# A graph network kernel: the edge mask added by TensorE, two heads' maxima in one VectorE instruction

## The chip, the cores and the metric

The kernel runs on one core of one Trainium2 chip. The metric is the device time of one execution in microseconds (us), as the median over several runs. A profiled execution adds a trace: every instruction of every engine with its start and its duration in nanoseconds (ns), and who released whom. The engines are TensorE (PE in the rows; its weight loads are PEld), VectorE (DVE), ScalarE (ACT), GpSimd (POOL) and SyncE (SP, which issues transfers).

## What is computed

Four graph layers are applied to 3,125 nodes with 50,000 edges; the edges are sorted by their target node (`dst`). Layers 0 and 3 are attention layers. For each edge they build a message (gathered source row plus target row, weighted by a small matrix product of edge features, then a vector product with the edge's direction), a logit for each head (4 heads in layer 0, 8 in layer 3) and a value, and then take a softmax over the edges of each target. Cut to what matters:

```python
a    = ...                                    # (edges, heads): the logits
amax = jax.ops.segment_max(a, dst, num_segments=n)
ex   = jnp.exp(a - amax[dst])
den  = jax.ops.segment_sum(ex, dst, num_segments=n)
agg  = jax.ops.segment_sum(ex / den[dst] * h, dst, num_segments=n)   # h: the values
```

Layers 1 and 2 have no attention and no maximum.

## The kernel before, in words

The nodes are cut into 25 blocks of 125 targets (`PB`, `NB`). The edges are padded into 220 groups (`NG`) of 256 edges (`GE`), so that each group's targets lie in one block. `attention_edges` runs once for layer 0 and once for layer 3, each a loop over the 220 groups. It is a software pipeline written by hand: each engine has its own program, a list of stages, and each stage works on an older group than the one that enters. On VectorE, one step of the loop (one group enters) is, in this order, with the lag of the group in brackets:

`tensor` (2), `locate` (6), `argue` (5), `add` (6), `logits` (3), `weight` (5), `maxima` (4), `second_product` (3, layer 0 alone), `one_hot` (0).

On TensorE in layer 3: `front` (1), `turn_first` (2), `maxima` (4), `more_maxima` (4), `edge_weights` (1), `dense` (2), `fetch` (4), `turn_logits` (3), `total` (5). In layer 0: `turn_second` (4), `front` (1), `maxima` (4), `turn_first` (2), `values` (4), `edge_weights` (1), `dense` (2), `fetch` (4), `turn_logits` (3), `total` (5). Each queue is worked off strictly in that order; six steps (`DEEP`) are unrolled into the body of a hardware loop.

The online softmax keeps a running maximum for each target and head (`mrun`). For each group the maximum of each target's edges is needed, with targets on the partitions:

- TensorE's `turn_logits` (L1424) turns the group's logits, split in three bfloat16 parts, into rows; ScalarE copies them to `log_t` (`rows_of_logits`, L1573).
- TensorE's `maxima` and `more_maxima` spread them: `spread_pairs` (L1475) multiplies `log_t` with a selecting matrix, so that all 125 partitions hold the logits of one head over the 256 edges, 125x256. Two heads fill one PSUM bank, a pair. The banks are those of `p_w`, `p_dst` and the two of `p_t`, so pair 0 shares its bank with the edge weights (L1376) and pairs 2 and 3 (layer 3 alone) share theirs with the turned tensor product (L1383), which ScalarE copies out first (L1545, `evac_first`). In layer 3, `more_maxima` therefore waits for that copy, and `edge_weights` waits until the maxima of pairs 0 and 1 are taken.
- `off` holds, for each target and edge, 0 where the edge belongs to the target and -1e30 elsewhere. ScalarE makes it from the turned one-hot matrix (L1538).
- VectorE's `maxima` (L1784) takes for each head one `tensor_tensor_reduce`: it adds `off` to the head's 256 columns, writes the sums to `junk` and the largest to a column of `mx`. Each shows in the trace as two instructions, CUSTOM_DVE_ANT_0 and the read of its accumulator. Then L1792, L1795 and L1798 renew the running maximum, and TensorE's `fetch` (L1488) hands it to the edges.

VectorE's `tensor` (L1699 first in layer 0, L1709 in layer 3; last L1673) needs the edge weights; its end lets `maxima` on TensorE start, and `turn_first`. VectorE's `argue` (L1804) needs the fetched maxima and ScalarE's `rows_of_logits` of a later group. At the head of `maxima` VectorE loads the number of the block into a register.

Of the kernel before, what the change touches and what calls it, by code (L numbers as in the profile page):

```python
# [19 lines left out]
PB, NB = 125, 25  # L20
# [1132 lines left out]
def attention_edges(k, tag, heads, keys, head_w, acc):  # L1153
# [10 lines left out]
    with k.phase(tag), nc.Block() as block:  # L1164
# [22 lines left out]
        off = [k.sb(f"off_block{s}", [PB, 2, 128]) for s in range(DEEP)]  # L1187
        junk = k.sb("junk", [PB, heads, GE])
# [154 lines left out]
        def _(pe):  # L1343
# [19 lines left out]
            def edge_weights(at):  # L1363
# [6 lines left out]
                if past(g, 3):  # L1370
                    pe.wait_ge(maxed, g * heads - 3 * heads + 4)
# [15 lines left out]
            def turn_first(at):  # L1387
                g, s, r = at
                pe.wait_ge(tensored, g * S1 + S1)
                if first:  # L1390
                    if past(g, 2):
                        pe.wait_ge(evac2, g - 1)
                elif past(g, 3):
                    pe.wait_ge(maxed, (g - 2) * heads)
                pe.sem_inc(pe_gate, 1)
                turn(ten[0], turned1)
# [58 lines left out]
            def maxima(at):  # L1455

                g, s, r = at
                pe.wait_ge(rowed, g + 1)

                pe.wait_ge(tensored, later(g, 3) * S1)  # L1460
                pe.sem_inc(pe_gate, 1)
                spread_pairs(0, 2)

            def more_maxima(at):

                g, s, r = at
                if not first:
                    pe.wait_ge(evac1, later(g, 3))
                    pe.sem_inc(pe_gate, 1)
                    spread_pairs(2, PAIRS)  # L1470

            def spread_pairs(lo, hi):
                for n in range(lo, hi):
                    for h in range(2):
                        last = pe.matmul(pair_bank[n][0:PB, h * GE:h * GE + GE],  # L1475
                                         select[:, 2 * n + h, :], log_t[:], start=True, stop=True,
# [43 lines left out]
        def _(act):  # L1520
# [3 lines left out]
            def front(at):  # L1524
# [11 lines left out]
                if past(g, DEEP):  # L1536
                    act.wait_ge(maxed, (g - DEEP + 1) * heads)
# [66 lines left out]
        def _(dve):  # L1604
# [167 lines left out]
            def maxima(at):  # L1772
# [3 lines left out]
                if past(g, 1):  # L1776
                    dve.wait_ge(maxed, g * heads)
                o = off[s][:].rearrange("p u e -> p (u e)")
                for n in range(heads):
                    if n % 2 == 0:  # L1780
                        dve.wait_ge(spread, g * PAIRS + n // 2 + 1)
                        dve.sem_inc(dve_gate, 1)
                    h = n % 2 * GE
                    dve.tensor_tensor_reduce(junk[:, n, :], pair_bank[n // 2][0:PB, h:h + GE], o, 1.0,  # L1784
                                             -BIG, ALU.add, ALU.max, mx[:, n:n + 1]).then_inc(maxed, 1)
                dve.wait_ge(maxed, g * heads + heads)
# [852 lines left out]
```

## Time and profile before

| what | value |
|---|---|
| median of 3 runs | 9832.48 us (9814.05 to 9838.8) |
| the profiled execution, its own time | 9837.26 us |
| its span, first to last instruction | 9835.2 us |
| mean granted TensorE clock | 0.777 of full speed |
| TensorE matmul / weight load busy | 81% / 69% |
| VectorE busy | 71% |
| ScalarE busy | 35% |
| GpSimd busy | 52% |
| L1784, as the page lists it | 3 groups of 880, 338.5, 336.0 and 319.7 us busy |

Busy shares are averages over seven stages with different limits; matmuls overlap in TensorE's pipeline, so its busy time is not a measure of its peak. The granted clock is the share of full speed that the chip gave TensorE: it is either whole (2.4 GHz) or half (1.2 GHz) at any moment. The span lies 2.1 us under the execution's own time. The costliest groups say little by themselves: what an instruction is worth is read from the loop in which it stands, from the wait that ends last there.

### The profile page before, as it was taken

How to read it: one execution, taken by the hardware profiler on the slowest of the kernel's cores; microseconds unless marked ns; L12 is line 12 of the kernel's file. 1: busy time of each engine (PE TensorE's matmuls, PEld its weight loads, DVE VectorE, ACT ScalarE, POOL GpSimd, SP SyncE). 2: the span in 40 equal slices, each digit the busy share in tenths (PEclk: the TensorE clock that was granted, in tenths of full speed). 3: DMA queues.
4: the chain of work that ended last, by engine and by line, in shares of the span. 5: the costliest groups of instructions: out<-in, count | busy, mean ns of one | idle time of the engine just before them, and what ended most of it. 6: DMA issues, size and time to landing. Idle time of an engine off the chain costs nothing. (4 is left out here: it accounts for less than half of the span.)

```text
span 9835.2 us, 194154 instructions
## 1 busy us (share of the span) xinstructions
PE 7938.3 (81%) x41668; PEld 6769.0 (69%) x41668; DVE 6972.3 (71%) x28099; ACT 3491.1 (35%) x10365; POOL 5149.8 (52%) x6658
## 2 busy tenths in 40 slices
PE   0306888888888888999989997788788888888886
PEld 0205777777777776777767776677677777777775
DVE  4306888888888886666667775566788888888883
ACT  0002222222222222555556664688322222222222
POOL 6877777777764442444324442344555555555540
PEclk9998777777777776999989997555566666666665
DMA  5332222222221111222212221111222222222220
GB/s 197 78 60 45 45 45 45 45 45 45 45 37 32 31 31 19 53 54 54 49 42 57 57 57 28 46 48 47 47 42 41 41 41 41 41 42 41 41 36 9
DMA packets 684780, 468.51 MB, mean 48 GB/s; under 512 B 312707, under 2 KB 641592, under 8 KB 684003
## 3 DMA queue, kind: packets, MB, share of 16 engines
q0 software_dynamic: 256000, 249.17, 13.6%
q1 hardware_dynamic: 418178, 188.98, 7.7%
q10 hardware_dynamic: 10078, 25.68, 0.7%
q14 instruction: 477, 3.91, 0.1%
q8 instruction: 47, 0.77, 0.0%
HBM read 364.19 MB, written 97.24 MB: 47 GB/s over the span
## 5 line engine op out<-in xcount | busy, mean ns | idle before, releaser
L1316 POOL DMA_INDIRECT l_edges_message<-target_table,l_edges_index_dst x880 | 1411.3, 1604 | 268.7 <-issue 265.0
L745 POOL DMA_INDIRECT l_edges_message<-message_table,l_edges_index x880 | 835.1, 949 | 1164.2 <-DVE l_edges_index L858 1010.6
L822 PE MATMUL l_edges_sums<-l_edges_prod,l_edges_hot 128*125 128x192 f32 (+1 forms) x7040 | 1181.8, 321 | 16.6 <-DVE l_edges_prod L895 13.4
L1306 POOL DMA_INDIRECT l_edges_message<-message_table,l_edges_index x880 | 893.4, 1015 | 546.5 <-POOL l_edges_index_dst L1297 278.0
L1573 ACT ACTIVATE l_edges_logits_turned<-l_edges_head_logits 12x256 bf16<-12x256 f32 (+1 forms) x440 | 164.1, 373 | 2779.2 <-PE l_edges_head_logits L1424 2779.2
L822 PEld LDWEIGHTS l_edges_sums<-l_edges_prod,l_edges_hot 128*125 128x125 f32 x7040 | 1087.3, 188 | 40.3 <-issue 32.8
L1383 PE MATMUL l_edges_turned<-k_consts,l_edges_tensor_product 128*128 128x128 f32 x5280 | 904.9, 328 | 241.2 <-issue 169.4
L1412 PE MATMUL l_edges_dense<-l_edges_dense_v,l_edges_tensor_turned 128*128 128x96 f32 x5280 | 1068.4, 362 | 0.0
L1412 PEld LDWEIGHTS l_edges_dense<-l_edges_dense_v,l_edges_tensor_turned 128*128 128x128 f32 x5280 | 1042.9, 283 | 0.0
L782 ACT ACTIVATE l_edges_hot<-l_edges_hot,l_edges_rows 128x125 f32<-128x125 f32 x3080 | 938.7, 387 | 199.4 <-DVE l_edges_hot L873 198.6
L1383 PEld LDWEIGHTS l_edges_turned<-k_consts,l_edges_tensor_product 128*128 128x128 f32 x5280 | 785.1, 174 | 299.4 <-issue 295.6
L1545 ACT ACTIVATE l_edges_tensor_turned<-l_edges_turned 128x1024 f32<-128x1024 f32 x660 | 673.4, 1020 | 586.6 <-PE l_edges_turned L1383 584.4
L1376 PE MATMUL l_edges_weights<-k_weights,l_edges_features 16*128 16x224 f32 (+1 forms) x1760 | 598.6, 475 | 250.7 <-DVE l_edges_group_max L1784 212.9
L1280 POOL CAST l_edges_logit_parts<-l_edges_logits 128x8 bf16<-128x8 f32 (+1 forms) x440 | 179.0, 407 | 1129.2 <-DVE l_edges_logits L1758 736.0
L1376 PEld LDWEIGHTS l_edges_weights<-k_weights,l_edges_features 16*128 16x128 f32 (+1 forms) x1760 | 381.5, 240 | 349.7 <-issue 332.4
L1333 POOL DMA_INDIRECT rows_by_src<-l_edges_src_rows,l_edges_src_index x400 | 519.9, 1300 | 166.7 <-issue 165.3
L644 POOL DMA_INDIRECT rows_by_dst<-place_row_buffer,front_dst_slot x400 | 490.6, 1226 | 168.1 <-issue 121.4
L1408 PE MATMUL l_edges_dense<-k_weights,l_edges_tensor_turned 96*128 96x160 f32 (+1 forms) x1760 | 550.9, 408 | 0.0
L987 POOL TENSOR_TENSOR l_radial_variance<-l_radial_variance,k_minus_half 128x2 f32<-128x2 f32 x440 | 299.4, 698 | 454.6 <-DVE l_radial_variance L1113 454.6
L1500 PE MATMUL l_edges_values<-l_edges_exp,l_edges_hot 128*125 128x164 f32 (+1 forms) x1760 | 521.7, 437 | 2.3 <-DVE l_edges_exp L1831 1.2
L1450 PE MATMUL l_edges_values<-l_edges_vlin_v,l_edges_tensor_turned 128*128 128x96 f32 x2640 | 499.9, 341 | 0.0
L1784 DVE CUSTOM_DVE_ANT_0 l_edges_junk<-l_edges_weights,l_edges_off_block 125x256 f32<-125x256 f32 x880 | 338.5, 422 | 220.2 <-PE l_edges_weights L1475 88.2
(372 smaller groups left out, 18522.7 us busy)
## 6 DMA issues: line engine op xcount, KB each, us to landing
l_edges_rows<-rows_by_dst SPq DMA_DIRECT2D x660, 90.0 KB
l_edges_message<-message_table,l_edges_index POOLq DMA_INDIRECT x1760
rows_by_dst<-front_pad_d SPq DMA_DIRECT2D x20, 990.0 KB, 17.3
l_radial_rows<-rows_by_dst SPq DMA_DIRECT2D x220, 90.0 KB
place_row_buffer<-in_edge_rows_dram SPq DMA_DIRECT2D x50, 328.1 KB
rows_by_src<-front_pad_s ACTq DMA_DIRECT2D x20, 759.0 KB, 12.6
l_edges_rows<-rows_by_src SPq DMA_DIRECT2D x220, 69.0 KB
l_edges_message<-target_table,l_edges_index_dst POOLq DMA_INDIRECT x880, 3.4
```

What stands on the lines that cost most here:

```text
L745: pool.indirect_dma_start(out=msg[s][:, u, :], out_offset=None, in_=k.table, in_offset=bass.IndirectOffsetOnAxis(ap=idx[s][:, u:u + 1], ax ...
L782: last = act.activation(hot[s % 2][:, u, y + 4 - n_y, :], one_hot, ACT.Identity, scale=rows[s][:, u, lo_y + y:lo_y + y + 1])
L822: last = pe.matmul(out[0:PB, bank, col:col + n], hot[b][:, u, y, :], m, start=u == 0, stop=u == 1, skip_group_check=True)
L1306: pool.indirect_dma_start(out=msg[s][:, u, :], out_offset=None, in_=k.table, in_offset=bass.IndirectOffsetOnAxis(ap=idx[s][:, u:u + 1], ax ...
L1316: pool.indirect_dma_start(out=msg[s][:, u, :], out_offset=None, in_=k.table_dst, in_offset=bass.IndirectOffsetOnAxis(ap=idx_d[s][:, u:u + ...
L1333: pool.indirect_dma_start(out=k.by_src, out_offset=bass.IndirectOffsetOnAxis(ap=src_idx[n][:, col:col + 1], axis=0), in_=src_rows[n][:, co ...
L1376: last = pe.matmul(p_w[:, u, 0:WN], feat[s][0:kd, u * 128:u * 128 + 128], wr, start=True, stop=True)
L1383: last = pe.transpose(p_t[:, u, t * 128:t * 128 + 128], src[:, u, t * 128:t * 128 + 128], k.const("ident"))
L1408: pe.matmul(p_d[:, u * DW:u * DW + n], ten_t[0][0:kk, u, 0, :], DL, start=True, stop=True, skip_group_check=True)
L1412: last = pe.matmul(p_d[:, lo:lo + FV], ten_t[0][:, u, 1 + i, :], dense_v[:, i, :], start=i == 0, stop=i == 2, skip_group_check=True)
L1500: last = pe.matmul(p_v[0:PB, 320:320 + VW], hot[s][:, u, :], ex[:, u, :, :].rearrange("p h q -> p (h q)"), start=u == 0, stop=u == 1, skip ...
L1545: act.activation(dst[:].rearrange("p u t e -> p u (t e)"), p_t[:], ACT.Copy)\
```

## The change

The mask is added on TensorE instead of VectorE. `off` becomes bfloat16. After each spread matmul (now `stop=False`), a second matmul with the bfloat16 identity as weights and `off` as the moving operand adds the mask into the same 256 columns of PSUM. VectorE then takes the maxima of a pair with one `tensor_reduce` over the whole bank (125 x 2 x 256, maximum over the innermost), reads no mask and writes no `junk`. The counts of the semaphore `maxed` go by pairs instead of heads. A group of layer 0 thus has 4 matmuls (and 4 weight loads) more and, on VectorE, 2 instructions in place of 8; one of layer 3 has 8 matmuls more and 4 instructions in place of 16.

```diff
--- before.py
+++ after.py
@@ -1184,8 +1184,7 @@
         vv = k.sb("gated", [128, 2, FV])
         vals = [k.sb(f"values{s}", [128, 2, 160]) for s in range(DEEP)] if not first else None
         log_t = k.sb("logits_turned", [3 * heads, GE], BF16)
-        off = [k.sb(f"off_block{s}", [PB, 2, 128]) for s in range(DEEP)]
-        junk = k.sb("junk", [PB, heads, GE])
+        off = [k.sb(f"off_block{s}", [PB, 2, 128], BF16) for s in range(DEEP)]
         mx = k.sb("group_max", [PB, heads])
         mrun = k.sb("running_max", [PB, NB, heads])
         mnew = k.sb("new_max", [PB, heads])
@@ -1368,7 +1367,7 @@
                 if past(g, 1):
                     pe.wait_ge(tensored, g * S1)
                 if past(g, 3):
-                    pe.wait_ge(maxed, g * heads - 3 * heads + 4)
+                    pe.wait_ge(maxed, g * PAIRS - 3 * PAIRS + 2)
                 pe.sem_inc(pe_gate, 1)
                 kd = 16 if first else 65
                 wr = k.wt("l0_rbf") if first else k.wt("l3_rw3")
@@ -1391,7 +1390,7 @@
                     if past(g, 2):
                         pe.wait_ge(evac2, g - 1)
                 elif past(g, 3):
-                    pe.wait_ge(maxed, (g - 2) * heads)
+                    pe.wait_ge(maxed, (g - 2) * PAIRS)
                 pe.sem_inc(pe_gate, 1)
                 turn(ten[0], turned1)
 
@@ -1459,7 +1458,7 @@
 
                 pe.wait_ge(tensored, later(g, 3) * S1)
                 pe.sem_inc(pe_gate, 1)
-                spread_pairs(0, 2)
+                spread_pairs(0, 2, off[s][:].rearrange("p u e -> p (u e)"))
 
             def more_maxima(at):
 
@@ -1467,13 +1466,15 @@
                 if not first:
                     pe.wait_ge(evac1, later(g, 3))
                     pe.sem_inc(pe_gate, 1)
-                    spread_pairs(2, PAIRS)
-
-            def spread_pairs(lo, hi):
+                    spread_pairs(2, PAIRS, off[s][:].rearrange("p u e -> p (u e)"))
+
+            def spread_pairs(lo, hi, mask):
                 for n in range(lo, hi):
                     for h in range(2):
-                        last = pe.matmul(pair_bank[n][0:PB, h * GE:h * GE + GE],
-                                         select[:, 2 * n + h, :], log_t[:], start=True, stop=True,
+                        out = pair_bank[n][0:PB, h * GE:h * GE + GE]
+                        pe.matmul(out, select[:, 2 * n + h, :], log_t[:], start=True, stop=False,
+                                  skip_group_check=True)
+                        last = pe.matmul(out, ident_b[0:PB, 0:PB], mask, start=False, stop=True,
                                          skip_group_check=True)
                     last.then_inc(spread, 1)
 
@@ -1534,7 +1535,7 @@
                 act.activation(hot_t[s][:], oh, ACT.Copy).then_inc(copied, 2)
 
                 if past(g, DEEP):
-                    act.wait_ge(maxed, (g - DEEP + 1) * heads)
+                    act.wait_ge(maxed, (g - DEEP + 1) * PAIRS)
                 act.activation(off[s][:], oh, ACT.Copy, scale=BIG, bias=-BIG).then_inc(copied, 1)
 
             def evac(src_done, dst, counter, at):
@@ -1773,17 +1774,13 @@
                 g, s, r = at
                 blk = dve.value_load(k.block_of_dst[0:1, ds(g, 1)], min_val=0, max_val=NB - 1)
                 dve.wait_ge(copied, NF * g + NF)
-                if past(g, 1):
-                    dve.wait_ge(maxed, g * heads)
-                o = off[s][:].rearrange("p u e -> p (u e)")
-                for n in range(heads):
-                    if n % 2 == 0:
-                        dve.wait_ge(spread, g * PAIRS + n // 2 + 1)
-                        dve.sem_inc(dve_gate, 1)
-                    h = n % 2 * GE
-                    dve.tensor_tensor_reduce(junk[:, n, :], pair_bank[n // 2][0:PB, h:h + GE], o, 1.0,
-                                             -BIG, ALU.add, ALU.max, mx[:, n:n + 1]).then_inc(maxed, 1)
-                dve.wait_ge(maxed, g * heads + heads)
+                for n in range(PAIRS):
+                    dve.wait_ge(spread, g * PAIRS + n + 1)
+                    dve.sem_inc(dve_gate, 1)
+                    dve.tensor_reduce(mx[:, 2 * n:2 * n + 2],
+                                      pair_bank[n][0:PB, :].rearrange("p (h e) -> p h e", h=2), AX_X,
+                                      ALU.max).then_inc(maxed, 1)
+                dve.wait_ge(maxed, g * PAIRS + PAIRS)
                 if past(g, 1):
                     dve.wait_ge(fetched, g)
                     dve.wait_ge(exped, g * 2)
```

## Rows read from the trace of the kernel before

**Rows 1.** The page, part 1: busy time and share of each engine.

```profile
PE 7938.3 (81%) x41668; PEld 6769.0 (69%) x41668; DVE 6972.3 (71%) x28099; ACT 3491.1 (35%) x10365; POOL 5149.8 (52%) x6658
```

**Rows 2.** Windows of the two attention loops: busy by engine, granted clock, DMA.

```profile
796.90:3778.20 2981.30, 2576.98 (x15226) 2285.05 (x15226) 2443.46 (x10016) 831.89 (x2179) 1955.61 (x2578) 0.79 0.23 41
6978.00:9576.00 2598.00, 2187.19 (x10451) 1937.27 (x10452) 2109.64 (x9787) 623.12 (x1742) 1386.34 (x2179) 0.66 0.22 41
```

**Rows 3.** VectorE's first instruction of a step: count, shortest/median/longest ns, first and last start.

```profile
L1699 DVE TENSOR_TENSOR l_edges_prod<-l_edges_weights,l_edges_message x220: 407/416/426, 796.9 to 3778.2; 128x256 f32<-128x256 f32 x110
...
L1709 DVE TENSOR_TENSOR l_edges_tensor_product<-l_edges_weights,l_edges_message x220: 281/283/293, 6978.0 to 9576.0; 128x128 f32<-128x128 f32 x110
```

**Rows 4.** VectorE's waits, layer 3, 7200 to 9400 us: total, times, longest.

```profile
DVE l_edges_tensor_product L1709 <- issue: 87.6, 31, 3.1
DVE l_edges_exp_arg L1804 <- ACT l_edges_logits_turned L1573: 84.5, 90, 1.2
```

**Rows 5.** TensorE's waits in the same stretch.

```profile
PE l_edges_weights L1376 <- DVE l_edges_group_max L1784: 184.9, 184, 1.8
PE l_edges_turned L1475 <- ACT l_edges_tensor_turned L1545: 124.3, 185, 1.3
```

**Rows 6.** VectorE's waits, layer 0, 1000 to 3500 us.

```profile
DVE l_edges_exp_arg L1804 <- ACT l_edges_logits_turned L1573: 91.0, 60, 2.0
...
DVE l_edges_junk L1784 <- PE l_edges_weights L1475: 47.0, 48, 1.4
```

**Rows 7.** TensorE's waits in that stretch of layer 0.

```profile
PE l_edges_turned L1383 <- issue: 144.0, 117, 1.6
```

**Rows 8.** Timeline of VectorE, one group of layer 3: start, us, then the instruction.

```profile
8500.76 0.42 DVE L1784 CUSTOM_DVE_ANT_0 l_edges_junk<-l_edges_weights,l_edges_off_block 125x256 f32<-125x256 f32 x1 [0.40 <-PE l_edges_spread L1475]
...
8501.11 0.42 DVE L1784 CUSTOM_DVE_ANT_0 l_edges_junk<-l_edges_weights,l_edges_off_block 125x256 f32<-125x256 f32 x1
...
8502.14 0.08 DVE L1784 DVE_READ_ACCUMULATOR2_ANT l_edges_group_max<- 125x1 f32 x1
...
8503.52 0.08 DVE L1784 DVE_READ_ACCUMULATOR2_ANT l_edges_group_max<- 125x1 f32 x1
8503.75 0.17 DVE L1792 TENSOR_TENSOR l_edges_new_max<-l_edges_running_max,l_edges_group_max 125x8 f32<-125x8 f32 x1
```

**Rows 9.** Timeline of VectorE, one group of layer 0.

```profile
2003.28 0.43 DVE L1784 CUSTOM_DVE_ANT_0 l_edges_junk<-l_edges_weights,l_edges_off_block 125x256 f32<-125x256 f32 x1 [0.40 <-issue]
...
2004.98 0.16 DVE L1792 TENSOR_TENSOR l_edges_new_max<-l_edges_running_max,l_edges_group_max 125x4 f32<-125x4 f32 x1 [0.24 <-DVE l_edges_group_max L1784]
```

**Rows 10.** VectorE's groups by shape, layer 3: count | busy us, mean ns | idle before.

```profile
L1662 DVE TENSOR_TENSOR l_edges_cross_terms<-l_edges_prod,l_edges_rows 128x576 f32<-128x576 f32 x184 | 138.1, 751 | 0.0
...
L1756 DVE TENSOR_TENSOR l_edges_alpha_act<-l_edges_alpha_act,k_rows 128x128 f32<-128x128 f32 x184 | 53.7, 292 | 6.3
L1758 DVE TENSOR_REDUCE l_edges_logits<-l_edges_alpha_act 128x16 f32<-128x128 f32 x185 | 52.9, 286 | 6.3
L1709 DVE TENSOR_TENSOR l_edges_tensor_product<-l_edges_weights,l_edges_message 128x128 f32<-128x128 f32 x184 | 52.3, 284 | 87.6 <-issue 87.6
```

**Rows 11.** Timeline of TensorE in layer 3, at two groups.

```profile
8176.53 1.91 PE L1383 MATMUL l_edges_turned<-k_consts,l_edges_tensor_product 128*128 128x128 f32 x8
8178.37 0.68 PE L1475 MATMUL l_edges_weights<-l_edges_logits_turned,l_edges_head_rows 24*125 24x256 bf16 x2
...
8190.54 0.62 PE L1475 MATMUL l_edges_turned<-l_edges_logits_turned,l_edges_head_rows 24*125 24x256 bf16 x4 [0.63 <-ACT l_edges_tensor_turned L1545]
8192.01 1.27 PE L1376 MATMUL l_edges_weights<-k_weights,l_edges_features 65*128 65x224 f32 x4 [0.86 <-DVE l_edges_group_max L1784]
```

**Rows 12.** Timeline of TensorE in layer 0, at one group.

```profile
2192.31 0.38 PE L1475 MATMUL l_edges_spread<-l_edges_logits_turned,l_edges_head_rows 12*125 12x256 bf16 x2
2193.76 1.06 PE L1383 MATMUL l_edges_turned<-k_consts,l_edges_tensor_product 128*128 128x128 f32 x8 [1.07 <-issue]
```

**Rows 13.** TensorE's groups by shape, layer 3: the spread matmuls of pairs 2, 3.

```profile
L1475 PE MATMUL l_edges_turned<-l_edges_logits_turned,l_edges_head_rows 24*125 24x256 bf16 x740 | 129.0, 299 | 124.3 <-ACT l_edges_tensor_turned L1545 124.3
```

## The prediction

> **What bounds the kernel now.** I began with the busy shares [rows 1]: no engine is full, TensorE comes nearest. That is a mean over stages, so the second view was the windows of the two loops that the change touches [rows 2]. In both, VectorE is busy for about 81% (2443 of 2981 us, 2110 of 2598 us) and TensorE's matmuls for 86% and 84%, at a granted clock of 0.79 and 0.66. Two engines near full at once mean that it has to be settled step by step. The third view was the first instruction of a VectorE step: 220 of them from 796.9 to 3778.2 us and from 6978.0 to 9576.0 us [rows 3], so 219 intervals, 13.61 us a step in layer 0 and 11.86 us in layer 3.
>
> Then the waits. In layer 3 (2200 us, some 184 steps) VectorE stands still for 87.6 us in 31 gaps of 2.8 us, put down to "issue" [rows 4]: about one in six steps, the jump back of its loop of six. It stands in 90 of 184 steps, 0.94 us each, until ScalarE has copied the turned logits [rows 4]; behind that copy stands TensorE's row from `edge_weights` to `turn_logits`. Of such a wait some 0.4 us would be there anyway: VectorE loads the block number first, as the 0.40 ahead of the first maximum shows, where TensorE had long been done [rows 8]. The 19% in which VectorE is not busy are mostly such loads, jumps and the waits of one instruction for the one before it, and a shorter instruction shortens the step all the same. TensorE on its side waits in every step of layer 3: 184.9 us in 184 steps, 1.00 us each, until the maxima of pairs 0 and 1 are taken, and before that 124.3 us in 185, 0.67 us each, until ScalarE has emptied the turned banks [rows 5]. So in layer 3 VectorE's own row bounds about half the steps, and in the other half a circle: maxima of pairs 0 and 1, `edge_weights`, `dense`, `fetch`, `turn_logits`, ScalarE's copy, `argue`, and down VectorE's row to the maxima again.
>
> In layer 0 TensorE has more to do (both turns and the values). VectorE waits for the turned logits in 60 of some 184 steps (91.0 us), and for the spread logits themselves in 48 (47.0 us, 0.98 each) [rows 6]. TensorE waits there 144.0 us in 117 steps, 1.23 us each, ahead of `turn_first` [rows 7]: it needs the bank that ScalarE empties after `exps`.
>
> **VectorE's part.** Before, a head costs 0.35 us from start to start (8500.76 to 8501.11), and the eight of layer 3 take 2.99 us up to L1792 (8503.75) [rows 8]; the four of layer 0 take 1.70 us (2003.28 to 2004.98) [rows 9]. The new instruction has no row: a reduction of 512 columns out of PSUM. The nearest rows are the reduction of 128 columns, 286 ns, and the slope between 128 and 576 columns, (751 - 284) / 448 = 1.04 ns a column [rows 10]. That gives 286 + 384 x 1.04 = 686 ns, and, as instructions that don't wait for each other start some 0.08 us before the end of the one ahead (0.42 long, 0.35 apart [rows 8]), 0.60 us from start to start. From the last accumulator read's end to L1792 lie 0.15 us in layer 3 and 0.24 us in layer 0 [rows 8, 9]. I keep them, since L1792 takes its address from a register. The new sum is 3 x 0.60 + 0.69 + 0.15 = 2.64 us in layer 3, 0.35 less, and 0.60 + 0.69 + 0.24 = 1.53 us in layer 0, 0.17 less. Fewer instructions save little, since the same columns are still read one by one.
>
> Bounds: if the gap belonged to the accumulator reads and fell to 0.03, 0.47 and 0.38 less. From below: does a PSUM source cost more? L1709 reads 128 columns of PSUM in 284 ns, L1756 the same number from SBUF in 292 [rows 10], so no. The Trainium skill, "VectorE: DVE Perf Modes", in its section on the TRN2 errata, gives PSUM sources 62 cycles more of fixed cost than SBUF sources, 65 ns at the 0.96 GHz it states; by that four reductions would cost 0.26 us more and layer 3 would gain 0.09 us a step instead of 0.35, layer 0 0.04. This trace speaks against it, by the two rows just named. Without the page the lower end is still a reduction that is 0.09 us dearer than the slope says, at which layer 3 gains nothing; I take the slope's.
>
> **TensorE's part.** Each mask matmul has the shape of a spread matmul but for the rows of its weights. A spread matmul adds 0.12 us to a run ((0.62 - 0.38) / 2, x4 against x2 [rows 11, 12]). At the half clock it is longer in the ratio in which eight turns are, 1.91 to 1.06 us [rows 11, 12]: 0.22 us. One alone takes 0.62 - 3 x 0.12 = 0.26 us fast and 1.8 times that, 0.47, slow; the mean of those of pairs 2 and 3, 299 ns [rows 13], lies a fifth of the way, so about one in five ran slow. Four masks (two pairs) thus cost 0.48 us, at worst 0.86 us.
>
> In layer 3 the masks of pairs 0 and 1 stand ahead of the wait for the turned banks, 0.67 us long on average, 0.63 in the group shown [rows 5, 11]: covered. Those of pairs 2 and 3 stand ahead of the wait of `edge_weights` (1.00 on average, 0.86 in the group shown [rows 5, 11]). The first two pairs are now done 0.60 + 0.69 = 1.29 us after the first start instead of 1.46 (8500.76 to 8502.22 [rows 8]), so that wait shrinks to 0.83 us, of which the masks take 0.48. `edge_weights` starts 0.17 us earlier where the cover holds. In a slow step, 0.86 us of masks, it starts at about the old time or 0.03 later, and what is queued behind it (`dense`, `fetch`, `turn_logits`, `total`, the next `front`) with it. VectorE needs pair 2 1.2 us after pair 0; TensorE had it done by then on average (its idle 1.00 us ends 0.14 us behind the 1.46), with one mask pair to spare.
>
> In layer 0 the four masks lie ahead of the 1.23 us wait of `turn_first` in 117 of 184 steps (1.07 us in the group shown [rows 7, 12]): covered. In the 48 steps in which VectorE waits for the spread logits, pair 0's two masks, 0.24 us, come on the path and eat VectorE's 0.17 us.
>
> Nothing else moves. ScalarE writes `off` in bfloat16, the same count of columns; it is busy for 832 of 2981 us in layer 0, 623 of 2598 in layer 3 [rows 2]. No new wait stands in front of the masks: TensorE has waited for `off` three steps before. SP's and GpSimd's queues issue the same transfers; no DMA is added.
>
> **The sum.** Layer 3: in the 94 of 184 steps bounded by VectorE 0.35 us, in the 90 bounded by the circle 0.17 less 0.04 for slow steps, 0.13: 0.51 x 0.35 + 0.49 x 0.13 = 0.24. Some steps of the first kind have little slack to the turned logits and turn into the second; I take 0.04 off, 0.20 us, x 220 = 44 us. Layer 0: of 184 steps 60 are bounded by the turned logits and gain nothing (the masks don't lie on that row either); of the 48 that wait for the spread logits I count half as among the 60; 100 remain: 0.17 x 100 / 184 = 0.09 us, x 220 = 20 us. Together 64 us less than the profiled execution's 9837.3 us (span 9835.2 and 2.1 around it), so 9773; it lies 4.8 us above the median of the runs, so on the median's scale 9832.5 - 64 = 9768.
>
> **The rivals.**
> - *The clock rises with the work.* In layer 3 the clock is 0.66 with TensorE's many short waits [rows 2, 5]; the masks fill them. If more of the circle then runs fast, the waits for turned logits shrink: beyond the 0.4 us of the load they hold (84.5 - 36) / 184 = 0.26 us a step in layer 3 and (91.0 - 24) / 184 = 0.36 us in layer 0 [rows 4, 6], 137 us over both loops. Half of it, 68 us, gives 9700. The Trainium skill, "TensorE: Matmul & The Clock Gate", section on the clock gate, has the throttled state as the default and activity as what releases it, which would go this way; rows 2 agree as far as the loop with the higher matmul share has the higher clock (0.79 against 0.66), but two loops prove little. Against it: the shorter VectorE row is what let TensorE idle. Chance 0.17.
> - *TensorE takes back what VectorE gives.* The masks leak onto the circle in both loops by some 0.15 us a step, or the reduction is 0.07 us dearer than the slope: 9832, give or take 25. Chance 0.21.
> - *The masks bind (the other side).* In layer 3 the run of pairs 2 and 3 begins only when ScalarE has emptied the turned banks. In steps at the half clock the masks of both halves fall behind one another, 1.7 us, against cover of 0.67 + 0.83 us. `edge_weights` and then `argue` come late, and VectorE's gain is lost as waiting. It decides as soon as the slow spreads are more than about half of them, not one in five [rows 13]. With 0.3 us a step in layer 3 and the 0.24 us of pair 0 in a third of layer 0's steps: 66 + 18 = 84 us, 9915. Chance 0.17.
> - The forecast: 9768, its own range 9735 to 9800. Chance 0.45.
>
> **How the numbers follow.** The predicted time is the forecast's. The range reaches down to the clock's case and up to half of the binding one: 9685 to 9870. A measurement of this kernel tells a change from none at about 0.3%, 30 us: faster means below 9803, slower above 9862. Faster: 0.42 of the forecast's 0.45 and the clock's 0.17, and 0.01 of the second rival, 0.60. Same: 0.03, 0.19 and 0.01 of the binding one, 0.23. Slower: 0.16 and 0.01, 0.17.
>
> **What would show it.** In the trace after: the reduction at 0.69 us, 0.60 apart; L1792 2.65 us after the first reduction's start in layer 3 and 1.5 us in layer 0; the x4 run of pairs 2 and 3 as x8 of some 1.1 us; the wait of `edge_weights` for the maxima still there but near 0.35 us; steps of 11.66 and 13.52 us. I am wrong if the reduction takes over 0.75 us, if that wait of `edge_weights` is gone in most steps, if the waits of L1804 for the turned logits grow beyond 1 us in most steps, or if the granted clock moves by more than 0.03 in either loop.

## The result, and the profile after

| | before | after |
|---|---|---|
| median | 9830.26 us (9814.05 to 9838.8, 4 runs) | 10150.72 us (10041.31 to 10191.96, 4 runs) |
| ratio | | 1.0291, 95% interval 1.0208 to 1.0374 |
| span of the profiled execution | 9835.2 us | 10189.8 us |
| TensorE, VectorE busy | 81%, 71% | 86%, 68% |

The change makes the kernel 2.9% slower; I had forecast 9768 us, 0.6% faster, and a range up to 9870. The ratio is of fast runs alone: it leaves out the run of 10191.96 us, which lies over 1.5% above the shortest and is also the profiled one. The two loops, by the first VectorE instruction of a step (count, shortest/median/longest ns, first and last start) and by windows between these starts, answer to [rows 3] and [rows 2]:

```profile
L1700 DVE TENSOR_TENSOR l_edges_prod<-l_edges_weights,l_edges_message x220: 406/416/426, 795.5 to 3769.9; 128x256 f32<-128x256 f32 x110
```

```profile
L1710 DVE TENSOR_TENSOR l_edges_tensor_product<-l_edges_weights,l_edges_message x220: 277/284/294, 6976.5 to 9927.8; 128x128 f32<-128x128 f32 x110
```

```profile
795.50:3769.90 2974.40, 2750.80 (x16102) 2323.24 (x16102) 2412.92 (x8715) 828.99 (x2179) 1979.38 (x2578) 0.82 0.24 41
6976.50:9927.80 2951.30, 2857.57 (x12186) 2213.65 (x12187) 2084.73 (x7183) 622.89 (x1742) 1374.71 (x2179) 0.67 0.20 36
```

The first window is layer 0, the second layer 3. Layer 0 takes 2974.4 us instead of 2981.3. Layer 3 takes 2951.3 instead of 2598.0, 353 us more, and the whole span is 355 us longer: the loss lies in layer 3 alone. There TensorE's matmuls went from 84% to 97% of the window (2858 of 2951 us) at nearly the same clock (0.66 and 0.67). VectorE's busy time fell by 25 us. The size of the loss varies from execution to execution (211 to 362 us between the shortest and the longest of the four and the median before), its place doesn't: e3 below, the same instructions in the same order, was profiled in 10043.91 us and has 12.81 us a step in layer 3, against 11.86 before.

What TensorE waited for in layer 3 (7200 to 9400 us), all that the view holds, beside [rows 5]:

```profile
PE l_edges_turned L1382 <- DVE l_edges_tensor_product L1674: 66.4, 54, 4.4
```

The 184.9 us ahead of `edge_weights` and the 124.3 us ahead of pairs 2 and 3 are both gone, the first of them one of the prediction's own signs of being wrong: no cover is left, TensorE is the bound. Now VectorE waits for TensorE, in the same stretch, pair after pair:

```profile
DVE l_edges_group_max L1780 <- PE l_edges_turned L1477: 155.3, 268, 0.9
DVE l_edges_exp_arg L1801 <- ACT l_edges_logits_turned L1574: 106.0, 108, 1.3
...
DVE l_edges_group_max L1780 <- PE l_edges_weights L1477: 68.5, 76, 1.3
DVE l_edges_group_max L1780 <- PE l_edges_spread L1477: 62.1, 135, 0.9
```

The reason stands in TensorE's timeline. L1475 are the spread matmuls, L1477 the masks; the first fence is of a stretch at full clock (its last rows fall to half), the second of one at half clock. Before, such rows were drawn together as one run [rows 11]:

```profile
8501.53 0.32 PE L1475 MATMUL l_edges_turned<-l_edges_logits_turned,l_edges_head_rows 24*125 24x256 bf16 x1
8501.78 0.32 PE L1477 MATMUL l_edges_turned<-l_edges_off_block,l_edges_ident_bf 125*125 125x256 bf16 x1
8502.04 0.32 PE L1475 MATMUL l_edges_turned<-l_edges_logits_turned,l_edges_head_rows 24*125 24x256 bf16 x1
...
8503.04 0.32 PE L1475 MATMUL l_edges_turned<-l_edges_logits_turned,l_edges_head_rows 24*125 24x256 bf16 x1
8503.29 0.46 PE L1477 MATMUL l_edges_turned<-l_edges_off_block,l_edges_ident_bf 125*125 125x256 bf16 x1
8503.53 1.70 PE L1375 MATMUL l_edges_weights<-k_weights,l_edges_features 65*128 65x224 f32 x4
```

```profile
7585.53 0.47 PE L1475 MATMUL l_edges_weights<-l_edges_logits_turned,l_edges_head_rows 24*125 24x256 bf16 x1
7585.93 0.47 PE L1477 MATMUL l_edges_weights<-l_edges_off_block,l_edges_ident_bf 125*125 125x256 bf16 x1
...
7591.82 1.70 PE L1375 MATMUL l_edges_weights<-k_weights,l_edges_features 65*128 65x224 f32 x4
```

A matmul now starts 0.25 us after the one ahead, at the half clock 0.40, where the prediction put 0.12 and 0.22; and that holds for the spreads as well, not for the masks alone. The 16 of one step take 4.0 us at full clock (16 x 0.25) and 6.3 us in the second stretch (7585.53 to 7591.82). The weight loads of the first stretch are 0.13 us long, and each starts together with its own matmul (8501.53, 8501.78), none ahead of it:

```profile
8501.53 0.13 PEld L1475 LDWEIGHTS l_edges_turned<-l_edges_logits_turned,l_edges_head_rows 24*125 24x125 bf16 x1
8501.78 0.13 PEld L1477 LDWEIGHTS l_edges_turned<-l_edges_off_block,l_edges_ident_bf 125*125 125x125 bf16 x1
```

VectorE's side came as costed. Layer 3, a step in which it waits ahead of each pair, and layer 0, one in which it waits ahead of the first alone (beside [rows 8] and [rows 9]):

```profile
7603.02 0.69 DVE L1780 TENSOR_REDUCE l_edges_group_max<-l_edges_weights 125x2 f32<-125x512 f32 x1 [1.41 <-ACT l_edges_hot_t L1535]
7604.03 0.69 DVE L1780 TENSOR_REDUCE l_edges_group_max<-l_edges_spread 125x2 f32<-125x512 f32 x1 [0.32 <-PE l_edges_spread L1477]
7605.04 0.69 DVE L1780 TENSOR_REDUCE l_edges_group_max<-l_edges_turned 125x2 f32<-125x512 f32 x1 [0.31 <-PE l_edges_turned L1477]
7606.15 0.69 DVE L1780 TENSOR_REDUCE l_edges_group_max<-l_edges_turned 125x2 f32<-125x512 f32 x1 [0.42 <-PE l_edges_turned L1477]
7606.99 0.17 DVE L1789 TENSOR_TENSOR l_edges_new_max<-l_edges_running_max,l_edges_group_max 125x8 f32<-125x8 f32 x1
```

```profile
2005.01 0.69 DVE L1780 TENSOR_REDUCE l_edges_group_max<-l_edges_weights 125x2 f32<-125x512 f32 x1 [0.45 <-issue]
2005.62 0.68 DVE L1780 TENSOR_REDUCE l_edges_group_max<-l_edges_spread 125x2 f32<-125x512 f32 x1
2006.54 0.19 DVE L1789 TENSOR_TENSOR l_edges_new_max<-l_edges_running_max,l_edges_group_max 125x4 f32<-125x4 f32 x1 [0.24 <-DVE l_edges_group_max L1780]
```

A reduction is 0.69 us long and 0.61 from the next; the gaps to L1789 are 0.15 and 0.24 us, as kept. In layer 3 the reductions stand 1.01 to 1.11 us apart instead, about the pace of four matmuls, and the chain up to L1789 takes 3.97 us (7603.02 to 7606.99) where it took 2.99.

### The profile page after: what moved, and what is told of

It reads as the page before. It is cut to its first block and busy times, and to the rows that moved or that the text cites. A ratio compares the mean times of both kernels' runs of the same rounds, so it can differ in the third digit from the quotient of the medians.

```text
span 10189.8 us, 194356 instructions
## 1 busy us (share of the span) xinstructions
PE 8796.3 (86%) x44308; PEld 7090.1 (70%) x44308; DVE 6921.8 (68%) x24139; ACT 3487.9 (34%) x10365; POOL 5162.3 (51%) x6658
## 5 line engine op out<-in xcount | busy, mean ns | idle before, releaser
L1411 PE MATMUL l_edges_dense<-l_edges_dense_v,l_edges_tensor_turned 128*128 128x96 f32 x5280 | 1005.5, 346 | 0.0
L1411 PEld LDWEIGHTS l_edges_dense<-l_edges_dense_v,l_edges_tensor_turned 128*128 128x128 f32 x5280 | 980.8, 268 | 0.0
L1382 PEld LDWEIGHTS l_edges_turned<-k_consts,l_edges_tensor_product 128*128 128x128 f32 x5280 | 817.5, 177 | 127.6 <-issue 124.8
L1407 PE MATMUL l_edges_dense<-k_weights,l_edges_tensor_turned 96*128 96x160 f32 (+1 forms) x1760 | 529.6, 394 | 0.0
L1780 DVE TENSOR_REDUCE l_edges_group_max<-l_edges_weights 125x2 f32<-125x512 f32 x440 | 304.4, 692 | 295.6 <-PE l_edges_weights L1477 174.1
L1501 PE MATMUL l_edges_values<-l_edges_exp,l_edges_hot 128*125 128x164 f32 (+1 forms) x1760 | 496.0, 419 | 2.3 <-DVE l_edges_exp L1828 1.2
L1375 PEld LDWEIGHTS l_edges_weights<-k_weights,l_edges_features 16*128 16x128 f32 (+1 forms) x1760 | 410.3, 257 | 101.5 <-issue 81.3
L1449 PE MATMUL l_edges_values<-l_edges_vlin_v,l_edges_tensor_turned 128*128 128x96 f32 x2640 | 471.1, 326 | 0.0
```

Of the source, the lines that this page charges most:

```text
L1375: last = pe.matmul(p_w[:, u, 0:WN], feat[s][0:kd, u * 128:u * 128 + 128], wr, start=True, stop=True)
L1382: last = pe.transpose(p_t[:, u, t * 128:t * 128 + 128], src[:, u, t * 128:t * 128 + 128], k.const("ident"))
L1407: pe.matmul(p_d[:, u * DW:u * DW + n], ten_t[0][0:kk, u, 0, :], DL, start=True, stop=True, skip_group_check=True)
L1411: last = pe.matmul(p_d[:, lo:lo + FV], ten_t[0][:, u, 1 + i, :], dense_v[:, i, :], start=i == 0, stop=i == 2, skip_group_check=True)
L1501: last = pe.matmul(p_v[0:PB, 320:320 + VW], hot[s][:, u, :], ex[:, u, :, :].rearrange("p h q -> p (h q)"), start=u == 0, stop=u == 1, skip ...
```

## The experiments

Steps are (last start - first start) / 219 of the loop's first VectorE instruction; clocks are those of the windows between these starts, in the profiled execution. Ratios are against the kernel before on the same chip. "Few" rows are 12 in layer 0 and 24 in layer 3.

| kernel | spreads' rows | masks | median us | ratio, 95% interval | step, clock in layer 0 | step, clock in layer 3 |
|---|---|---|---|---|---|---|
| before | few | none | 9830 | | 13.61, 0.79 | 11.86, 0.66 |
| changed | few | 125 rows | 10151 | 1.0291, 1.0208 to 1.0374 | 13.58, 0.82 | 13.48, 0.67 |
| e1, old VectorE | few | 125 rows | 10226 | 1.042, 1.0386 to 1.0453 | 13.86, 0.82 | 13.37, 0.68 |
| e2, reductions alone | few | none | 9678 | 0.984, 0.9823 to 0.9856 | 13.41, 0.80 | 11.34, 0.67 |
| e3, masks overwrite | few | 125 rows | 10110 | 1.0286, 1.0269 to 1.0303 | 13.55, 0.83 | 12.81, 0.73 |
| e4, full rows | 125 | 125 rows | 9584 | 0.9751, 0.9735 to 0.9767 | 13.21, 0.88 | 11.13, 0.89 |
| e5, mask first, 512 columns | few | 125 rows, half as many | 9744 | 0.9908, 0.9891 to 0.9924 | 13.43, 0.83 | 11.74, 0.76 |
| e6, both | 125 | 125 rows, half as many | 9583 | 0.9748, 0.9732 to 0.9765 | 13.19, 0.88 | 11.12, 0.89 |
| e7, before with full rows | 125 | none, old VectorE | 9776 | 0.9942, 0.9926 to 0.9959 | 13.55, 0.81 | 11.67, 0.75 |
| e8, masks of few rows | few | few rows | 9742 | 0.9913, 0.9895 to 0.9931 | 13.40, 0.81 | 11.59, 0.69 |
| e9, reductions, full rows | 125 | none | 9668 | 0.9838, 0.9822 to 0.9854 | 13.30, 0.83 | 11.41, 0.77 |
| e10, e4 and edge features padded | 125 | 125 rows | 9571 | 0.9741, 0.9724 to 0.9757 | 13.22, 0.91 | 11.06, 0.90 |
| e11, 64 rows | 64 | 125 rows | 9975 (one run) | | 13.41, 0.87 | 12.70, 0.76 |
| e12, 97 rows | 97 | 125 rows | 9596 (one run) | | 13.26, 0.87 | 11.14, 0.87 |

**Which side loses.** e1 puts the old instruction back on VectorE, beside the masks (part of the difference to the changed kernel):

```diff
-                for n in range(PAIRS):
-                    dve.wait_ge(spread, g * PAIRS + n + 1)
...
+                    dve.tensor_tensor_reduce(junk[:, n, :], pair_bank[n // 2][0:PB, h:h + GE], o, 1.0,
+                                             -BIG, ALU.add, ALU.max, mx[:, n:n + 1]).then_inc(maxed, 1)
```

> TensorE adds the masks as in the changed kernel, but VectorE keeps its old instruction for each head and adds the mask once more (the output stays the same). Theory: the loss is TensorE's alone. In layer 3 of the changed kernel its matmuls are busy for 2858 of 2951 us and it waits for nobody but at the loop's jump, so VectorE's length doesn't matter: about the changed kernel's time, 10050 to 10250 us, layer 3 at 13.3 to 13.9 us a step. Rival: the loss comes from VectorE's reduction of a whole pair, which can only start when both heads stand; then this kernel, which starts at the same pair but reads a head at a time, comes out near the kernel before, 9830 to 9900 us.

e2 takes the masks out of the changed kernel:

```diff
-                        pe.matmul(out, select[:, 2 * n + h, :], log_t[:], start=True, stop=False,
-                                  skip_group_check=True)
-                        last = pe.matmul(out, ident_b[0:PB, 0:PB], mask, start=False, stop=True,
+                        last = pe.matmul(out, select[:, 2 * n + h, :], log_t[:], start=True, stop=True,
                                          skip_group_check=True)
```

> The changed kernel without the mask matmuls: VectorE's reductions of pairs over unmasked logits (left out is the mask: each target's maximum is then that over all edges of its group). Theory that the loss is TensorE's alone: VectorE's gain of 0.35 and 0.17 us a step is seen by itself, without the mask's costs, 9740 to 9800 us. Rival (the reduction is what loses): 9850 us or more.

e1 takes 10226 us, as expected, e2 9678: TensorE's part alone is worth the loss, and VectorE's part alone gains 1.6%. With the old, longer VectorE row the step of layer 3 is no longer than in the changed kernel (13.37 and 13.48 us), so TensorE sets it. e2 came out below its expectation of 9740 to 9800.

**Why a matmul takes 0.25 us.** Three theories: the weights alternate between few and 125 rows (A); the mask adds into columns just written (B); a 125-row load never overlaps (C). e3 changes `start=False` to `start=True` in the mask matmul, so that the mask overwrites the logits. e4 pads (the main lines; ScalarE's copy and the filling of `select` then write the first 3 x heads rows alone):

```diff
-        log_t = k.sb("logits_turned", [3 * heads, GE], BF16)
-        select = k.sb("head_rows", [3 * heads, heads, PB], BF16)
+        log_t = k.sb("logits_turned", [PB, GE], BF16)
+        select = k.sb("head_rows", [PB, heads, PB], BF16)
...
+            dve.memset(log_t[:], 0.0).then_inc(padding, 1)
+            dve.memset(select[:], 0.0).then_inc(padding, 1)
```

> The mask matmul overwrites instead of accumulating (start=True); left out is thereby the logits' part of the maxima. Same instructions, same weights in the same order. In the changed kernel a matmul starts 0.25 us after the one ahead, where the spread matmuls of before stand 0.11 apart. Theory A, the weights alternate between 24 (12) and 125 rows, and such a load does not run beside the matmul ahead (0.13 + 0.12 = 0.25): still 0.25 us apart, 10040 to 10190 us. Theory B, a matmul that adds into columns just written has to wait for them: 0.11 to 0.13 us apart, about 9780 us. Theory C, a load of 125 rows in bfloat16 never runs beside a matmul: 0.25 us, as A.

> The spread matmuls of the changed kernel use 125 rows too: the turned logits and the selecting matrix are padded with rows of zeros, so the weights no longer alternate in the number of rows. Theory A (the alternation of 24 and 125 rows): 0.11 to 0.14 us apart, the masks cost 0.5 us for two pairs as the prediction had it, 9740 to 9840 us. Theories B (adding into fresh columns) and C (any load of 125 rows): 0.25 us apart, 10040 to 10190 us.

TensorE's timeline of e3, then of e4:

```profile
8500.12 0.32 PE L1475 MATMUL l_edges_turned<-l_edges_logits_turned,l_edges_head_rows 24*125 24x256 bf16 x1
8500.37 0.32 PE L1477 MATMUL l_edges_turned<-l_edges_off_block,l_edges_ident_bf 125*125 125x256 bf16 x1
8500.62 0.32 PE L1475 MATMUL l_edges_turned<-l_edges_logits_turned,l_edges_head_rows 24*125 24x256 bf16 x1
```

```profile
8502.90 0.27 PE L1475 MATMUL l_edges_turned<-l_edges_logits_turned,l_edges_head_rows 125*125 125x256 bf16 x1
8503.01 0.27 PE L1477 MATMUL l_edges_turned<-l_edges_off_block,l_edges_ident_bf 125*125 125x256 bf16 x1
8503.12 0.27 PE L1475 MATMUL l_edges_turned<-l_edges_logits_turned,l_edges_head_rows 125*125 125x256 bf16 x1
...
8504.67 0.62 PE L1375 MATMUL l_edges_weights<-k_weights,l_edges_features 65*128 65x224 f32 x2 [0.94 <-DVE l_edges_group_max L1782]
```

Without adding, still 0.25 us: B falls. With 125 rows in every load, 0.11 us: C falls, A stands. In e4 each load starts some 0.11 us ahead of its own matmul (8503.01 for the matmul of 8503.12), beside the matmul before it:

```profile
8503.01 0.14 PEld L1475 LDWEIGHTS l_edges_turned<-l_edges_logits_turned,l_edges_head_rows 125*125 125x125 bf16 x1
8503.12 0.14 PEld L1477 LDWEIGHTS l_edges_turned<-l_edges_off_block,l_edges_ident_bf 125*125 125x125 bf16 x1
```

And the wait of `edge_weights` for the maxima, the cover of the prediction, is back (0.94 us in the row). e4 came out 156 us below the lower end of what was expected (9740). Its clock in layer 3 is 0.89 instead of 0.67, which no theory had counted with; more on this below.

**Which differences in rows count.** e8 gives the masks the spreads' rows, `ident_b[0:3 * heads, 0:PB]` and `mask[0:3 * heads, :]`. e11 and e12 are e4 with 64 and 97 in place of `PB` in the two tiles.

> The changed kernel with mask matmuls that have as many rows as the spreads, 24 (12): left out is the mask of all targets but the first 24 (12). Theory A once more: the rows don't change, so 0.11 us apart. Theory D (the rows hold the clock): clock of layer 3 near 0.67 to 0.72, time near that of reductions alone or a little above, 9680 to 9760 us. Theory E (the added matmuls hold it, whatever their rows): clock near 0.85 to 0.9, 9570 to 9620 us.

> The full-rows kernel with the spreads padded to 64 rows instead of 125. If any difference in the number of rows exposes the load: 0.25 us apart and 10000 to 10200 us. If only a great difference does (few rows against many): 0.11 us apart and 9580 to 9700 us.

> The same with 97 rows. If the rows count in quarters of the array (1 to 32, to 64, to 96, to 128), 97 and 125 are alike: 0.11 us apart, 9575 to 9620 us. If the exact number counts: 0.25 us apart and above 10000 us.

e11 came out a little below the 10000 us expected of 0.25 us, e8 and e12 within their ranges. The timelines of e8, e11 and e12:

```profile
8502.59 0.27 PE L1477 MATMUL l_edges_weights<-l_edges_off_block,l_edges_ident_bf 24*125 24x256 bf16 x1
8502.70 0.27 PE L1475 MATMUL l_edges_spread<-l_edges_logits_turned,l_edges_head_rows 24*125 24x256 bf16 x1
```

```profile
8500.28 0.32 PE L1477 MATMUL l_edges_weights<-l_edges_off_block,l_edges_ident_bf 125*125 125x256 bf16 x1
8500.53 0.32 PE L1475 MATMUL l_edges_weights<-l_edges_logits_turned,l_edges_head_rows 64*125 64x256 bf16 x1
```

```profile
8504.83 0.27 PE L1477 MATMUL l_edges_weights<-l_edges_off_block,l_edges_ident_bf 125*125 125x256 bf16 x1
8504.94 0.27 PE L1475 MATMUL l_edges_weights<-l_edges_logits_turned,l_edges_head_rows 97*125 97x256 bf16 x1
```

24 with 24, 97 with 125 and 125 with 125 rows stand 0.11 us apart; 24 with 125 and 64 with 125 stand 0.25. So it isn't the exact number: 97 and 125 count as the same shape, 64 and 125 don't. The Trainium skill, "TensorEngine Tiling (Array Packing)", says that a change of tiling mode drains TensorE (section Key Properties) and has modes of 32, 64 and 128 rows (section Available Configurations). That a load of 24 or 64 rows is taken in a mode of fewer rows is my inference, which no trace shows by itself; with it, these five pairs agree. Measured is the price: 0.14 us a change (0.25 - 0.11) at full clock and 0.19 at the half, 0.40 against 0.21 (e7 at half clock: two spreads of 125 rows from 8519.91 to 8520.33). Where between 64 and 97 rows the border lies, and whether 24 and 64 rows mix, was not measured.

**Fewer changes.** e5 writes the mask of a pair first, once over 512 columns, and lets both spreads add to it:

```diff
+                    pe.matmul(pair_bank[n][0:PB, :], ident_b[0:PB, 0:PB], mask, start=True, stop=False,
+                              skip_group_check=True)
                     for h in range(2):
-                        out = pair_bank[n][0:PB, h * GE:h * GE + GE]
...
+                        last = pe.matmul(pair_bank[n][0:PB, h * GE:h * GE + GE],
+                                         select[:, 2 * n + h, :], log_t[:], start=False, stop=h == 1,
+                                         skip_group_check=True)
```

> The changed kernel with one mask matmul of 512 columns per pair (the mask read twice), first, and then the two spreads of 24 (12) rows that add to it. Theory A (a change between few and 125 rows of weights costs the load's 0.13 us by itself): two such changes per pair instead of four, 0.36 + 0.11 + 0.25 = 0.72 us a pair instead of 1.00, 1.1 us a step less in layer 3: 9850 to 9980 us. If instead each mask matmul as such were slow, halving their number would give the same; what tells them apart is the distance from the first to the second spread of a pair, 0.11 us by theory A, 0.25 us if every matmul that adds is slow.

e6 is e5 with the padding of e4.

> As the run before, but the spreads padded with zeros to 125 rows. Theory A: no change of rows is left, 0.44 us a pair as in the full-rows kernel, with a third fewer matmuls: 9560 to 9600 us. If the number of matmuls rather than of columns holds the clock up, it is lower than in the full-rows kernel and the time nearer 9650 us.

e5's timeline, in which x2 are the two spreads of a pair:

```profile
8504.51 0.43 PE L1475 MATMUL l_edges_spread<-l_edges_off_block,l_edges_ident_bf 125*125 125x512 bf16 x1
8504.87 0.43 PE L1478 MATMUL l_edges_spread<-l_edges_logits_turned,l_edges_head_rows 24*125 24x256 bf16 x2
8505.23 0.43 PE L1475 MATMUL l_edges_turned<-l_edges_off_block,l_edges_ident_bf 125*125 125x512 bf16 x1
```

A pair takes 0.72 us (8504.51 to 8505.23), the expected sum, two changes instead of four. Its split is 0.36, 0.16 and 0.20 us instead of 0.36, 0.11 and 0.25 (the 0.16 is 0.43 less the 0.27 of a single spread). From spread to spread it is nearer 0.11 than 0.25, so adding as such is not slow. At 9744 us this kernel beats the expectation (9850 to 9980); the clock of layer 3 is 0.76, with which the expectation had not counted. e6 came out as expected and equals e4 within the intervals: with no change of rows left, a quarter fewer matmuls (three a pair instead of four) over the same columns gains nothing, which fits their being covered.

**The clock.** e7 pads the kernel before and changes nothing else; e9 pads e2.

> The kernel before, with the spread matmuls padded to 125 rows and nothing else: no masks on TensorE, VectorE's old instruction. The full-rows kernel had a granted clock of 0.89 in layer 3 where the kernel before has 0.66 and the one with reductions alone 0.67. Theory D, it is the rows that hold the clock up: the clock of layer 3 is above 0.75 and the time 9650 to 9780 us. Theory E, it is the added matmuls (or both together): 0.66 to 0.70 and 9810 to 9850 us.

> VectorE's reductions without any mask matmul (left out is the mask), and the spreads padded to 125 rows: the fourth corner beside reductions alone (few rows, no masks: 9678 us, clock of layer 3 0.67), masks of few rows (9742 us, 0.69) and the full-rows kernel (full rows, masks: 9584 us, 0.89). Theory D, rows hold the clock, more rows' worth of matmuls more so: 0.74 to 0.80 in layer 3 as in the kernel before with full rows (0.745), and 9600 to 9640 us; the masks of full rows would then pay for themselves. Rival: full rows are worth 57 us here as there and the masks cost nothing at the risen clock: 9620 us or less at a clock near 0.9.

With VectorE's reductions in all four, the clock of layer 3 and the time are: few rows, no masks 0.67, 9678; few rows, masks 0.69, 9742; full rows, no masks 0.77, 9668; full rows, masks 0.89, 9584. Masks of few rows cost 64 us and leave the clock nearly where it was. Full rows alone raise it by 0.10 and gain nothing that can be measured here (0.9838 and 0.984); the clock of e9 is as theory D expected, its time above both of the ranges given. Both together raise it by 0.22 and gain 84 us over full rows alone. VectorE's waits for the turned logits, at the end of the circle of layer 3, fall from 75.2 us in 68 steps (e9) to 18.9 us in 19 (e4) between 7200 and 9200 us: the circle binds more seldom. Neither D nor E holds alone.

In the kernel before, full rows gain 57 us (e7) at a clock of 0.75 instead of 0.66, a time within theory D's range and a clock at its lower edge. That this is the clock's work is not shown, for the padding also takes away a change of rows which the kernel before already pays in every step, from the turns (128 rows) to the first spread. Before, then e7, both at full clock:

```profile
8508.23 1.05 PE L1383 MATMUL l_edges_turned<-k_consts,l_edges_tensor_product 128*128 128x128 f32 x8
8509.21 0.43 PE L1475 MATMUL l_edges_weights<-l_edges_logits_turned,l_edges_head_rows 24*125 24x256 bf16 x2
8509.48 0.38 PE L1475 MATMUL l_edges_spread<-l_edges_logits_turned,l_edges_head_rows 24*125 24x256 bf16 x2
```

```profile
8505.22 1.07 PE L1383 MATMUL l_edges_turned<-k_consts,l_edges_tensor_product 128*128 128x128 f32 x8
8506.12 0.38 PE L1475 MATMUL l_edges_weights<-l_edges_logits_turned,l_edges_head_rows 125*125 125x256 bf16 x2
8506.34 0.38 PE L1475 MATMUL l_edges_spread<-l_edges_logits_turned,l_edges_head_rows 125*125 125x256 bf16 x2
```

From the first turn to the second pair it is 1.25 us before and 1.12 in e7, 0.13 us less: by my estimate up to 57 us over 440 steps, if all of it lay on the path that bounds them. So e7 can't tell the two apart. e9 takes the same change away from e2 and gains nothing.

**One more matmul padded.** e10 pads the edge features (16 rows) and their weights to 128 rows in layer 0:

```diff
-                kd = 16 if first else 65
-                wr = k.wt("l0_rbf") if first else k.wt("l3_rw3")
+                kd = 128 if first else 65
+                wr = rbf[:] if first else k.wt("l3_rw3")
```

> The full-rows kernel, and in layer 0 the matmul of the edge features too padded from 16 to 128 rows, a float32 one. Theory A and D: one change of rows less on either side of it and more rows: some 0.1 to 0.3 us a step in layer 0, 9520 to 9565 us. Rival (in float32, whose loads and matmuls are longer, nothing is exposed, and layer 0's clock of 0.88 has little left to rise): 9575 to 9595 us.

9571 us lies between the two ranges expected (up to 9565, and from 9575), and its interval overlaps e4's. Layer 0's clock rose to 0.91 and its step stayed (13.22), as the rival had it. It is the fastest kernel of these by its median, but not measurably faster than e4.

## Why the prediction was wrong

- **The step that failed** is the price in TensorE's part: "Each mask matmul has the shape of a spread matmul but for the rows of its weights. A spread matmul adds 0.12 us to a run", and four masks "cost 0.48 us, at worst 0.86 us". The rows of its weights were what mattered. Four masks and their four spreads take 8 x 0.25 = 2.0 us instead of 0.48 for the spreads: 1.5 us more at full clock, 3.0 us a step of layer 3, where the prediction had 0.96 (8 x 0.12). The windows bear it out: matmuls are busy for 13.05 us a step instead of 9.99 (2857.57 and 2187.19 over 219), 3.06 more. The cover that the prediction counted was 0.67 and 0.83 us, 1.5 in all; the step of the profiled execution grew by 1.62. I took the 0.12 from runs of equal shapes and gave it to an alternating run; the bound that I set ("at worst 0.86") was of the clock alone. The trace before held a hint: behind the turns of 128 rows the first pair of spreads is 0.43 us long and 0.27 from the next, which is 0.38 long.
- **"Covered", for pairs 0 and 1 and `edge_weights`**, holds in part at 0.11 us a matmul. In e4 TensorE waits again for the maxima ahead of `edge_weights`, 147.8 us in 154 of some 180 steps (7200 to 9200 us). In e8, with the masks at the price that the prediction gave them, it waits 62.8 us in 92 of some 173 steps, so in nearly half of them no cover is left, and e8 takes 64 us more than e2. That e8 (9742 us) lies within the forecast's own range of 9735 to 9800 is luck: VectorE's part gave 154 us (e2) where 64 were forecast in all, and the masks took back 64 where the sum had less than 10. e8 leaves out most of the mask, but its instructions are of the same count and columns.
- **VectorE's part**: reduction 0.69 us (predicted 0.69), 0.61 apart (0.60), gaps to L1789 as kept. By the 62 cycles of "VectorE: DVE Perf Modes" of the Trainium skill, section on the TRN2 errata, each reduction out of PSUM would by my estimate have been 65 ns longer than the slope says, 0.75 us; the trace has 0.69 and doesn't agree. What a step gains by it was set too low: e2 gains 0.52 us a step in layer 3 (11.86 to 11.34) and 0.20 in layer 0, where I had 0.35 and 0.17 before taking off for steps that other engines bound, and 0.20 and 0.09 behind that. Beyond the shorter chain, the waits behind it shrink too: between 7200 and 9200 us VectorE's for the turned logits from 75.9 to 55.8 us.
- **Layer 0**: 13.58 us a step against 13.52 predicted. e2 shows that VectorE's part gives 0.20 there; the four spreads and four masks, 2.0 us (8 x 0.25) instead of 0.48, take most of it back. That the loss ends there fits the 1.23 us that TensorE waited ahead of `turn_first` in this loop: in the changed kernel the view of that stretch (1000 to 3500 us) has no such wait any more.
- **The binding rival** had the mechanism (the masks outgrow their cover in layer 3, `edge_weights` comes late and VectorE's gain is lost as waiting), and the wrong condition: not more slow spreads, but a dearer price at either clock. It gave 9915, since it worked from the same 0.12.
- **The clock rival** asked for a clock that rises with TensorE's work. In the changed kernel it stayed at 0.67 in layer 3 though TensorE was busy for 97% as the profile counts it (matmuls 0.25 us apart are drawn 0.32 long, so the time of the changes is in it); in e4 it rose to 0.89 at 75% (1823 of 2437 us). Nor does idle time explain where it falls: of the eight runs of 16 that end between 8503 and 8602 us, one is at half clock throughout and one at full; in the other six the matmuls grow from 0.32 to some 0.47 us among the last four of the run, as at 8503.29 above, with no wait in the run. Why the same masks raise the clock beside spreads of 125 rows and not beside spreads of 24 stays open. That it depends on the rows is shown by e7 and e9; by which rule isn't.

## What to carry to other kernels

Price a matmul put into a run by its neighbours: if its weights have few rows and theirs many (24 or 64 beside 125 here), each change costs on its own, on the old instructions too. Rows of zeros cost nothing in the run (0.11 us either way) and can take the change away; here they turned a loss of 2.9% into a gain of 2.5%. Look in the trace for such a change that is already there, and read its price. Before counting on a cover, ask what the price would be if two loads could not overlap, and make that the far end of the range.

## What the runs showed of the hardware that I had not expected

- A change between weights of 24 or 64 rows and of 125 costs 0.14 us at full clock; 97 and 125 rows mix freely (e3, e4, e8, e11, e12).
- Weights with more rows, even rows of zeros, come with a higher granted clock, though no column of work was added: in layer 3 0.66 to 0.75 in the kernel before (e7) and 0.67 to 0.77 with reductions alone (e9), both by zeros; 0.69 to 0.89 with masks (e8 to e4).
- A reduction of 512 columns takes 0.69 us from PSUM, what the slope between instructions of 128 and 576 columns gives.
